# A table for where the pairs of maxima stand in TensorE's loop, and the weighted sum in one piece unless a pair stands in its middle

### Which function is being tuned?

```python
q = x @ Wq + bq
k = x @ Wk + bk
v = x @ Wv + bv
...
scores = jnp.einsum('bghnd,bhsd->bghns', q, k)
attn = jax.nn.softmax(scores / SCALE, axis=-1)
out = jnp.einsum('bghns,bhsd->bghnd', attn, v)
...
return out @ Wo + bo
```

### Which lines change?

The places of the pairs came from a formula that spread them evenly over the steps. Now they come from a table with one hexadecimal digit a step, whose four bits are the four places (8 is place 0, 1 is place 3). The 395 pairs and the 237 steps stay. Before, 79 pairs stood in each of the places 0, 1 and 2, and 158 in place 3; now it is 97, 90, 117 and 91. The weighted sum was issued in two halves of 256 queries in every step; now it is issued as 512 queries at once, except in the steps where a pair stands in place 3. VectorE takes the pairs in the same order as before.

```diff
-PLACES = (0.1, 0.3, 0.5)
+PLACES = ("4a94a52a952a952a5542a52a94a94a4a5542a52a952a952a"
+          "5542a52a952a952a5542a2a4a952a52a5542a52a952a952a"
+          "5542a52a952a952a5542a52a94a94a9a5542a2a4a952a52a"
+          "5542a52a952a952a5542a52a94a94a9a5542a52a94a94a9a"
+          "5542a2a4a952a52a5542a52a952a952a5542a52a952a4")
...
 def places():
-    found = {}
-    for m in range(MTILES):
-        at = m * FILLED / MTILES
-        found.setdefault((int(at), sum(at % 1 >= one for one in PLACES)), []).append(m)
+    found, m = {}, 0
+    for step, digit in enumerate(PLACES):
+        for place in range(4):
+            if int(digit, 16) >> (3 - place) & 1:
+                found[step, place] = m
+                m += 1
+    assert m == MTILES
     return found
...
-                def weighted(step, part):
+                def weighted(step, first, end):
 
                     grp, kc = divmod(step, KC)
-                    some = slice(part * QB // 2, (part + 1) * QB // 2)
-                    if part == 0:
+                    some = slice(first, end)
+                    if first == 0:
                         pe.wait_ge(s["s_read"], s_entry(b, "pair", step, 1) + (1 + S_RING))
...
                     for h in range(G):
                         last = mm(banks[HB * h:HB * (h + 1), O_BANK, some], v1[:, kc, grp % KV, :], probs[step % PROBS_RING][:, h, some],
-                                  start=kc == 0 and part == 0, stop=kc == KC - 1, skip_group_check=True)
-                    if part == 1:
+                                  start=kc == 0 and first == 0, stop=kc == KC - 1, skip_group_check=True)
+                    if end == QB:
                         last.then_inc(s["av"], 1)
...
-                    if step >= 1:
-                        weighted(step - 1, 0)
-                    for m in maxima_at(step, 3):
-                        maxima(m)
-                    if step >= 1:
-                        weighted(step - 1, 1)
+                    if step >= 1 and not maxima_at(step, 3):
+                        weighted(step - 1, 0, QB)
+                    elif step >= 1:
+                        weighted(step - 1, 0, QB // 2)
+                        for m in maxima_at(step, 3):
+                            maxima(m)
+                        weighted(step - 1, QB // 2, QB)
...
-                for part in range(2):
-                    weighted(STEPS - 1, part)
+                weighted(STEPS - 1, 0, QB)
```

More of the change, by code:

```diff
@@ L97 @@
 LAST_OF = {one[0]: m for m, one in enumerate(MAXIMA)}
-FILLED = GROUPS * KC - KC - 3
-PLACES = (0.1, 0.3, 0.5)
-def places():
-    found = {}
-    for m in range(MTILES):
-        at = m * FILLED / MTILES
-        found.setdefault((int(at), sum(at % 1 >= one for one in PLACES)), []).append(m)
+PLACES = ("4a94a52a952a952a5542a52a94a94a4a5542a52a952a952a"
[3 more added lines that the diff above has]
+          "5542a2a4a952a52a5542a52a952a952a5542a52a952a4")
+def places():
+    found, m = {}, 0
[5 more added lines that the diff above has]
+    assert m == MTILES
     return found
@@ L116, in maxima_at @@
 def maxima_at(step, place):
-    return MAXIMA_AT.get((step, place), [])
+    return [MAXIMA_AT[step, place]] if (step, place) in MAXIMA_AT else []
 def tiles_of_step(step):
```

### Where does the old version spend its time?

How to read it: one execution, slowest core, us unless ns; L and a number is a source line. 1 busy time by engine, 2 the same in 40 slices (tenths; PEclk the granted TensorE clock), 3 DMA queues, 4 the chain that set the end, 5 groups by cost and what they waited for, 6 DMA issues and landing times.

```text
span 3889.3 us, 90799 instructions
## 1 busy us (share of the span) xinstructions
PE 3673.8 (94%) x37002; PEld 1637.1 (42%) x37002; DVE 3183.1 (82%) x6057; ACT 2713.8 (70%) x3714; POOL 827.0 (21%) x1696
## 2 busy tenths in 40 slices
PE   5999999999899999999989999999998999999998
PEld 3566332333466533333356653333335665333233
DVE  3798999997389899989638989999954998989984
ACT  3444888888454488888844458888894445888888
POOL 5554000000355400000045530000004553000000
PEclk9999999999999999999999999999999999999999
DMA  1000000000000000000000000000000000000000
GB/s 50 15 14 24 2 12 2 12 7 2 13 14 15 23 2 12 2 12 7 2 14 15 14 22 2 12 1 12 7 2 16 14 15 18 1 12 2 12 7 7
DMA packets 43466, 43.38 MB, mean 11 GB/s; under 512 B 8112, under 2 KB 42800, under 8 KB 43056
## 3 DMA queue, kind: packets, MB, share of 16 engines
q1 hardware_dynamic: 43056, 37.57, 3.1%
HBM read 20.78 MB, written 16.78 MB: 10 GB/s over the span
## 4 chain that ended last, share of the span: by engine, by line
PE 69%; ACT 19%; DVE 6%; issue 4%; POOL 3%; ACTq 0%; POOLq 0%; DVEq 0%
PE bank L1687 18%; ACT am L850 15%; PE bank L1517 11%; PE bank L1675 9%; DVE mx L1081 3%; PE bank L1285 3%; PE bank L1437 3%; PE bank L1449 2%; PE bank L1427 2%; PE bank L1506 2%; PE bank L1337 2%; PE bank L1353 2%; PE bank L1357 2%; ACT q L829 2%; PE bank L1733 1%
## 5 line engine op out<-in xcount | busy, mean ns | idle before, releaser
L1081 DVE TENSOR_REDUCE mx<-bank 128x1 f32<-128x512 f32 (+1 forms) x4096 | 2575.6, 683 | 165.5 <-PE bank L1517 136.9
L850 ACT ACTIVATE am<-bank 128x1024 f32<-128x1024 f32 x2048 | 1981.1, 1023 | 318.5 <-PE bank L1675 305.0
L1687 PE MATMUL bank<-am,v 128*32 128x256 f32 x16384 | 1227.5, 389 | 10.8 <-ACT osb L839 7.4
L1675 PE MATMUL bank<-q,k 50*128 50x512 f16 x4096 | 734.8, 382 | 64.1 <-ACT am L850 13.7
L1517 PE MATMUL bank<-k,q 48*128 48x512 f16 (+1 forms) x6400 | 760.0, 305 | 26.7 <-DVE mx L1081 20.1
L1687 PEld LDWEIGHTS bank<-am,v 128*32 128x32 f32 x16384 | 365.9, 108 | 549.3 <-issue 476.2
L606 POOL TENSOR_TENSOR qrows<-mmax,per_unit 128x8 f16<-128x8 f32 x128 | 29.4, 230 | 2197.1 <-DVE mmax L1089 2197.1
L1517 PEld LDWEIGHTS bank<-k,q 48*128 48x128 f16 x6400 | 243.4, 93 | 597.8 <-DVE mx L1081 427.0
L1675 PEld LDWEIGHTS bank<-q,k 50*128 50x128 f16 x4096 | 190.2, 93 | 517.2 <-ACT am L850 269.9
L672 ACT ACTIVATE am<-bank 128x512 f32<-128x512 f32 x128 | 69.5, 595 | 213.5 <-PE bank L1337 213.5
L509 POOL TENSOR_TENSOR am<-am,causal 128x512 f32<-128x512 f32 x128 | 159.7, 1269 | 233.7 <-ACT am L672 233.7
(11 more groups left out here) (179 smaller groups left out, 3693.7 us busy)
## 6 DMA issues: line engine op xcount, KB each, us to landing
xin<-in_L_attn_x_dram SPq DMA_DIRECT2D x64, 128.0 KB, 2.2
xres_dram<-xn2T SPq DMA_DIRECT2D x64, 128.0 KB, 1.7
yt<-xres_dram SPq DMA_DIRECT2D x16, 512.0 KB, 3.8
out_dram<-yt SPq DMA_DIRECT2D x16, 512.0 KB, 2.9
wqkv<-in_L_attn_W_qkv_dram SPq DMA_DIRECT2D x1, 768.0 KB, 5.4
wu<-in_L_ffn_Wu_dram SPq DMA_DIRECT2D x2, 256.0 KB, 5.0
wve<-in_L_ffn_Wv_dram SPq DMA_DIRECT2D x2, 256.0 KB, 5.3
woe<-in_L_ffn_Wo_dram SPq DMA_DIRECT2D x1, 512.0 KB, 5.2
```

The source lines that it names most:

```text
L850: a.activation(probs[step % PROBS_RING][:, 2 * pair:2 * pair + 2, :], score_banks(entry), ACT.Exp, scale=HD ** -0.5).then_inc(s["s_read"], 1)
L1081: v.reduce_max(mx[pu % MAX_RING][:, side, r:r + rows, column:column + 1] if rows == 1 else mx[pu % MAX_RING][:, side, r:r + rows, column], ...
L1675: last = mm(score_banks(entry)[:, side, :], k1[rows, g, key], full[rows, :], start=True, stop=True)
L1687: last = mm(banks[HB * h:HB * (h + 1), O_BANK, some], v1[:, kc, grp % KV, :], probs[step % PROBS_RING][:, h, some], start=kc == 0 and part ...
```

### What were the times without the change?

| | |
|---|---|
| time, median of 3 | 3896.71 us (3892.83 to 3899.5) |
| profiled execution | 3891.26 us, span 3889.3 us |
| PE, busy in the span | 3673.8 us (94%), 37002 matmuls |
| DVE | 3183.1 us (82%) |
| ACT | 2713.8 us (70%) |
| weighted sum, L1687, PE | 1227.5 us, x16384 |
| pairs of maxima, L1517, PE | 760.0 us, x6400 |
| reductions, L1081, DVE | 2575.6 us, x4096 |
| exponentials, L850, ACT | 1981.1 us, x2048 |

### What happened to the run time?

New time over old: 0.9824, so faster.

The changed kernel takes 3827.57 us (median of four, 3823.66 to 3831.23) against 3896.89 us before on the same chip: 69.3 us less, a ratio of 0.9824 (95% interval 0.9812 to 0.9836). The forecast was 3852 us, in a range of 3825 to 3885; the time lies 2.6 us above its lower end.

A forecast was written before the change was run, and what follows sets the result against it. The prediction took TensorE to bound the second layer's loop, until VectorE fills up. 62 us saved by fewer splits, nothing for whole sums, less 17 us for new waits, left 45 us: 3852 us, within 3825 to 3885.

The forecast's parts named there:

- TensorE sets the pace, and a split of a sum costs 0.23 us: In the second layer's loop TensorE is busiest; each split less saves about 0.23 us, 268 fewer save 62 us.
- The whole sum of 512 queries is worth nothing by itself: In the weighted sums, 512 columns at once cost the same 1.01 us as two runs of 256; nothing counted.
- VectorE would fill up to 93.7%: In the second layer's loop, 62 us less lifts VectorE's busy share from 91.1% to 93.7%.
- 17 us were taken off for new waits: Pairs in places 0 and 2 stall TensorE for VectorE, 0.1 to 0.2 us in some 60 steps a batch row.
- The rival: In steps with pairs in places 0 and 2, waits of 0.35 us x 240 = 84 us; about 3918 us; slower 0.10.

### Why was the prediction right, and where one of its steps was not?

**The main cause.** The time fell from 3896.9 to 3827.6 us because the table moves pairs of maxima out of the middle of the weighted sums (158 to 91 a batch row) without adding waits in sum. By prices read in the trace this takes 61 us of work from TensorE, the engine that sets the loop's pace, and its waits fell by about 7 us, together the 68 us by which the loops became shorter. With the table alone and every sum still in halves the kernel took 3834.1 us, 61 us less than before; with whole sums alone and the old places it took 3894.4, the same as before (ratio 0.9998, 0.9989 to 1.0008).

**TensorE sets the pace, and a split of a sum costs 0.23 us.** Right as a price of work, though less work is less time only where no wait takes its place (below). A sum in one run takes 1.00 to 1.01 us to the next matmul and a half by itself 0.57, so a split costs 0.13 to 0.14; the pair inside costs 0.32 us against 0.22 ahead of scores. The forecast was 62 us of work, the full count of every step gives 61. The Trainium skill, "TensorEngine Tiling (Array Packing)", section "Key Properties", states that a change of tiling mode drains TensorE. The trace agrees as far as it goes: the sums use 32 output rows a head and the pairs 128, and a half that a pair follows takes 0.57 us where one that another half follows takes 0.44 (1.01 less 0.57). No run changed the mode by itself, so that the drain is the reason is not shown.

**The whole sum of 512 queries is worth nothing by itself.** Right within the noise: whole sums alone, at the old places, moved the loops by 0.2 us; with the table in place they shortened them by 3.5 us (2344.8 to 2341.3).

**VectorE would fill up to 93.7%.** Measured 93.4% in a like stretch, from 91.1%. VectorE does hold TensorE up in the changed kernel: with its reductions halved in length the kernel took 3754.3 us, 73 us less.

**17 us were taken off for new waits.** This step failed, in its size and in its sign: in sum the waits fell, by about 7 us. It did not follow from its own figures either, since 0.1 to 0.2 us in 240 steps (60 in each of four batch rows) are 24 to 48 us. So 45 us were forecast where 69 came. The prediction said that a pair in place 2 behind one in place 0 (one ahead of the step's scores, one behind them) would cost 0.1 to 0.2 us in some 60 steps a batch row. It costs 0.50 us in 67, which is 134 us in the four rows. But a step with places 0 and 3 (ahead of the scores and in the middle of the sum), behind a step with one pair, had cost 0.28 us of waiting in the kernel before, 316 times, 88 us, and this was left out of the sum. PE's busy time covers most of it, but the starts in its timeline show it: 0.83 us from the scores to the sum behind them, against 0.53 where nothing waits. Most of the 0.50 us is the same wait: a step with one pair holds 1.76 us of work for TensorE (scores 0.44, pair 0.32, sum 1.00), less than the 1.93 us that ScalarE takes for its two exponentials (1980.5 us for 1024 steps), so the scores of the step behind it wait for ScalarE. With the exponentials halved in length in the kernel before most of the old wait went (0.83 us for the scores became 0.52, and the loops up to the last pair lost 72 us of these 88; the kernel took 3795.0 us). With the reductions halved in the changed kernel 0.3 of the 0.50 us stayed; only the other 0.2 was VectorE's. So the new wait mostly takes the place of the old one, and a step with places 0 and 3 that comes right after one with places 0 and 2 waits for nobody: 2.21 us instead of 2.51.

**Why the table, and not just fewer splits.** With an even formula that leaves 79 splits a batch row, fewer than the table's 91, the kernel took 3873.4 us: 71 us less work, 47 us more waits. There a step with places 0 and 2 (2.49 us) replaces each with 0 and 3 (2.51 us), and the 0.23 us saved is waited away in the same step. With no split at all the kernel took 3996.1 us, 240 us of new waits against 144 us less work, since two pairs with only scores between them cannot start closer than about 1.16 us while VectorE reads whole banks. The table puts a step with places 0 and 3 behind 30 of its 67 steps with places 0 and 2, and never behind a step with one pair. Added up step by step from the starts, over the steps with pairs: in the 760 that carry nothing else, the waits went from 151 us before to 158 with the table and 189 with 79 splits. The steps with places 0 and 2 wait 126 us where those with 0 and 3 had waited 69, but the steps with places 1 and 3 fell from 60 to 30, and those with one pair from 22 to 2. In the 184 steps that also carry shift rows or output work, the time above the prices went from 156 us to 142 with the table and 165 with 79 splits. The table gives 148 of these 184 only one pair, where the formula gives one pair to 60, so that short steps are rarer among the others. That this placing is what saves the waits there is a reading of these sums; no run tried it by itself.

**The rival** (waits of 0.35 us more than paying for the saved splits, 3918 us) had the right kind of wait, and even one larger than it said, 0.50 us. It failed because it added this to waits that it replaced.

### What carries over to other kernels?

In a stream that one engine runs in order, an instruction group in the middle of another pays the interruption but also spaces the work for the engine behind. Before it is moved, add up each step's work from start to next start and compare it with the time the step takes: what is left over is a wait that the busy share does not show, and a new wait in its place costs only the difference. Look also at which step stands ahead: here a step with a split sum took 2.21 us behind a long step and 2.51 behind a short one.

### What did the runs show of the hardware?

Four float32 matmuls of 512 columns, each into 32 output rows of its own, take as long as eight of 256 (1.00 and 1.01 us to the next matmul), with half the weight loads. The busy share of TensorE read 97% in a stretch (483.16 of 500 us) in which steps of about 2.5 us waited 0.3 us. In one of them it read 2.39 of 2.51 us, with 2.22 us of work: the record of a matmul (0.38 us) is longer than the distance at which the next can follow (0.22), so a group that waits for a bank between two of its members stays mostly busy in the record. The distance from start to start gave the wait away (scores 0.83 us instead of 0.53). Where TensorE had only scores and sums to do, in the last 19 steps of a batch row, the steps took 1.83 and 1.98 us by turns for 1.53 us of its work, and 1.54 us with the exponentials halved in length.
